# x stored as rows of 16 KB and moved by one transfer per batch; two of GpSimd's lag products put later

**Profiler page.** The page is one execution under the profiler, slowest core; times in us unless marked ns, Lnnn a source line. Parts: engine busy times, 40 slices in busy tenths (PEclk is TensorE's granted clock), DMA queues, the critical chain, the costliest instruction groups (busy, mean ns, idle before and its releaser), DMA issues.

```text
span 1123.8 us, 11525 instructions
## 1 busy us (share of the span) xinstructions
PE 849.2 (76%) x3813; PEld 357.9 (32%) x3813; DVE 807.3 (72%) x1046; ACT 517.0 (46%) x1014; POOL 553.7 (49%) x357
## 2 busy tenths in 40 slices
PE   5588045577685589798689878888788888878887
PEld 3244022365582323243112211111111111114466
DVE  0223779976563333338899999999999999994365
ACT  0137141118425266557455555555555444444621
POOL 0000646753001000001599999999999999981100
PEclk8799568668655599989555766755656656669876
DMA  9900000070010000000111101100110110000001
GB/s 224 184 1 1 0 1 0 0 164 1 1 57 1 0 1 1 1 1 19 37 26 41 32 15 36 41 24 18 41 39 13 30 41 24 17 1 1 1 15 27
DMA packets 28248, 33.08 MB, mean 29 GB/s; under 512 B 10142, under 2 KB 27550, under 8 KB 27678
## 3 DMA queue, kind: packets, MB, share of 16 engines
q1 hardware_dynamic: 28190, 32.36, 13.0%
HBM read 17.57 MB, written 1.20 MB: 17 GB/s over the span
## 4 chain that ended last, share of the span: by engine, by line
PE 34%; DVE 30%; issue 13%; ACT 10%; POOL 7%; SPq 3%; DMA 2%; DVEq 0%; ACTq 0%; POOLq 0%
DVE pair_arrays L1579 12%; DVE pair_arrays L1563 5%; ACT pair_arrays L897 4%; PE PS L750 3%; POOL pair_arrays L1243 3%; PE PS L722 3%; PE PS L576 3%; PE PS L732 2%; PE PS L842 2%; PE PS L512 2%; DMA big<-in_x 2%; DVE pair_arrays L1385 2%; PE PS L483 2%; ACT PS L897 2%; SPq L360 2%
## 5 line engine op out<-in xcount | busy, mean ns | idle before, releaser
L1243 POOL TENSOR_TENSOR pair_arrays<-pair_arrays 128x736 f32<-128x736 f32 x192 | 332.4, 1747 | 25.1 <-DVE pair_arrays L1579 24.8
L897 ACT ACTIVATE PS<-PS,A_negative 128x368 f32<-128x368 f32 x384 | 191.6, 538 | 127.8 <-PE PS L732 127.2
L1579 DVE TENSOR_TENSOR_SCAN pair_arrays<-PS,scan_carry,pair_arrays 128x368 f32<-128x368 f32 x256 | 236.5, 965 | 0.7 <-ACT PS L897 0.4
L750 PE MATMUL PS<-pair_arrays,weights 128*32 128x368 f32 x768 | 137.2, 734 | 2.2 <-POOL pair_arrays L1243 2.2
L1205 POOL TENSOR_TENSOR big<-pair_arrays 128x1104 f32<-128x1104 f32 (+15 forms) x32 | 60.5, 1910 | 154.0 <-DVE pair_arrays L1339 118.3
L1563 DVE TENSOR_TENSOR pair_arrays<-pair_arrays,PS 128x736 f32<-128x736 f32 x144 | 128.9, 895 | 8.1 <-PE PS L722 7.9
L1579 DVE TENSOR_TENSOR_SCAN pair_arrays<-PS,pair_arrays 128x368 f32<-128x368 f32 x128 | 110.4, 905 | 2.3 <-ACT PS L897 2.3
L722 PE MATMUL PS<-spread_rows,token_weights 96*128 96x368 bf16 x192 | 65.9, 437 | 37.6 <-DVE pair_arrays L1563 23.8
L1251 POOL TENSOR_TENSOR pair_arrays<-pair_arrays,token_weights 128x736 f32<-128x736 f32 x48 | 84.0, 1751 | 18.4 <-ACT token_weights L897 18.4
L722 PE MATMUL PS<-pair_arrays,token_weights 96*128 96x368 bf16 x192 | 72.3, 475 | 24.6 <-DVE pair_arrays L1563 19.1
L1264 POOL TENSOR_TENSOR pair_arrays<-big 128x368 f32<-128x368 f32 x24 | 18.8, 806 | 133.0 <-PE PS L652 133.0
(11 more groups left out here) (190 smaller groups left out, 1272.8 us busy)
## 6 DMA issues: line engine op xcount, KB each, us to landing
big<-in_x SPq DMA_DIRECT2D x8, 1024.0 KB, 21.1
big<-decay_rows SPq DMA_DIRECT2D x4, 1104.0 KB, 16.4
spread_rows<-pair_arrays SPq DMA_DIRECT2D x96, 46.0 KB, 1.9
pair_arrays<-pair_arrays SPq DMA_DIRECT2D x96, 46.0 KB, 1.9
spread_rows<-big SPq DMA_DIRECT2D x48, 46.0 KB, 1.9
pair_arrays<-big SPq DMA_DIRECT2D x48, 46.0 KB, 1.9
weights<-in_wts SPq DMA_DIRECT2D x1, 2204.0 KB, 22.3
big<-in_wexp SPq DMA_DIRECT2D x1, 1536.0 KB, 7.6
```

The costliest lines, as they stand in the source:

```text
L750: last = nc.tensor.matmul(PS[r:r + DB, seg % 2, 0:G], w("ysel")[:, (i // 2) * DB:(i // 2 + 1) * DB], hcbuf[t % NRING][:, h, :], start=Fals ...
L897: return nc.scalar.activation(o, i, fn, **kw)
L1243: nc.gpsimd.tensor_tensor(hcbuf[t % NRING], hbuf[t % NRING], c4(seg).unsqueeze(1).to_broadcast([128, 2, G]), ALU.mult).then_inc(s("hc_read ...
L1579: nc.vector.tensor_tensor_scan(hbuf[t % NRING][:, h, :], PS[:, 4 + 2 * (t % 2) + h, 0:G], bx[t % NRING][:, h, :], carry[:, a:a + 1] if k e ...
```

**Timings so far.**

- median of 3 runs: 1122.75 us (1122.41 to 1123.51)
- the profiled execution's own time: 1125.62 us
- its span: 1123.8 us
- granted TensorE clock, mean: 0.714
- PE busy: 849.2 us (76%)
- DVE (VectorE) busy: 807.3 us (72%)
- ACT (ScalarE) busy: 517.0 us (46%)
- POOL (GpSimd) busy: 553.7 us (49%)
- transfer big<-in_x: x8, 1024.0 KB each, median 21.1 us from issue to landing
- transfer weights<-in_wts: x1, 2204.0 KB, 22.3 us from issue to landing
- chain of waits, shares of the span: PE 34%, DVE 30%, issue 13%, ACT 10%, POOL 7%, SPq 3%, DMA 2%

**Computes.**

```python
h = tokens(x)                     # x: (4, 64, 128, 64); patches of 16 along T, rfft, times W.T
h = concat([h, txt], axis=1)      # (4, 1101, 64)
h = h + gated_memory(layernorm(h))    # first stage after the tokens, below
h = h + experts(layernorm(h))
h = h + mamba(layernorm(h))
h = h + routed_mlp(layernorm(h))

def gated_memory(x):              # per batch; step over the tokens
    q, k, v = x @ Wq + bq, (x @ Wk + bk) / 8, x @ Wv + bv
    i, f, o = split(x @ Wg + bg)
    log_i, log_f = 10 * tanh((i + input_bias) / 10), -softplus(f)
    def step(M, n, m):
        m1 = max(log_f + m, log_i)
        i_s, f_s = exp(log_i - m1), exp(log_f + m - m1)
        M = f_s[:, None] * M + i_s[:, None] * (v[:, None] * k[None, :])
        n = f_s * n + i_s * k
        h = sigmoid(o) * (M @ q) / max(abs(n @ q), 1e-6)
    out = all h
    return out / rms(out) * norm_scale
```

**Patch.** Outside the kernel, x is now stored as (4, 128, 4096), so that a partition's part of a batch lies in one row of 16 KB, and one transfer per batch reads it. The order of the transfers stays: the weights and the text behind the first batch. GpSimd multiplies products 0 and 2 (pair 0, lags 0 and 1) once q and k of pair 0 are there; products 1 and 3 (pair 1) wait until all q, k and v are there and VectorE has written both exponents. The product of v and the input factor still follows the first four. TensorE, which still takes product 1 before product 2, waits for three products there.

```diff
@@ -354,10 +354,8 @@
         @block.sync
         def _(sp):
             sp.dma_start(P1.rearrange("p a t -> p (a t)")[:, 0:NOG * 128 + OG * PATCH], wdft).then_inc(s("w_dft_in"), 16)
-            xv = x.rearrange("b c (m h r) v -> b h c m (r v)", h=2, r=RH)
             for b in range(B):
-                for hh in range(2):
-                    sp.dma_start(xs[half(hh), b, 0:NP_].rearrange("c m r v -> c m (r v)"), xv[b, hh]).then_inc(s(f"x_in{b}"), 16)
+                sp.dma_start(xs[:, b, 0:NP_].rearrange("c m r v -> c (m r v)"), x[b]).then_inc(s(f"x_in{b}"), 16)
                 if b == 0:
                     sp.dma_start(W_[:, :], wts).then_inc(s("w_in"), 16)
                     sp.dma_start(txt_sb[:, :].rearrange("t (b d) -> t b d", b=B),
@@ -414,7 +412,7 @@
 
             def tokens_pe(b):
 
-                pe.wait_ge(s(f"x_in{b}"), 32)
+                pe.wait_ge(s(f"x_in{b}"), 16)
                 for i, (m0, nm) in enumerate(((0, 8), (8, 8), (NP_, 1))):
                     if nm == 1:
                         pe.wait_ge(s("x_pad"), b + 1)
@@ -476,7 +474,7 @@
             for n in range(NL):
                 lag, p = n // NPAIR, n % NPAIR
                 size = CG * (L - lag)
-                pe.wait_ge(s("lag_prod"), n + 1)
+                pe.wait_ge(s("lag_prod"), 3 if n == 1 else n + 1)
                 if n >= NPAIR:
                     pe.wait_ge(s("lag_read"), n - 1)
                 for k in range(NG):
@@ -904,7 +902,7 @@
 
             def pad(b):
 
-                act.wait_ge(s(f"x_in{b}"), 32)
+                act.wait_ge(s(f"x_in{b}"), 16)
                 for hh in range(2):
                     ins = f(xs[half(hh), b, NP_], xs[64:128, b, NP_ - 1, RH - 1:RH, :].to_broadcast([64, RH, V]), ACT.Copy)
                 ins.then_inc(s("x_pad"), 1)
@@ -1196,18 +1194,27 @@
                 nc.gpsimd.memset(dend[:, :, 0:1], 0.0).then_inc(s("dend_ready"), 1)
                 pool.wait_ge(s("dend_ready"), 1)
 
-            pool.wait_ge(s("qkv_ev"), 3 * NGR)
-            pool.wait_ge(s("tok_ps"), 4)
-            for n in range(NL):
+            def lag_product(n):
+
                 lag, p = n // NPAIR, n % NPAIR
                 if n >= 4:
                     pool.wait_ge(s("lag_ps"), n - 3)
                 nc.gpsimd.tensor_tensor(prod[n % 4][:, 0:NC * (L - lag)].rearrange("p (c r) -> p c r", r=L - lag),
                                         chunks(q_[:, p, :])[:, :, lag:L], chunks(k_[:, p, :])[:, :, 0:L - lag],
                                         ALU.mult).then_inc(s("lag_prod"), 1)
-                if n == 3:
-                    pool.wait_ge(s("factors"), 2)
-                    nc.gpsimd.tensor_tensor(v_, v_, li, ALU.mult).then_inc(s("iv_ready"), 1)
+
+            pool.wait_ge(s("tok_ps"), 4)
+            pool.wait_ge(s("qkv_ev"), 2 * NG)
+            lag_product(0)
+            lag_product(2)
+            pool.wait_ge(s("qkv_ev"), 3 * NGR)
+            pool.wait_ge(s("exponents"), 2)
+            lag_product(1)
+            lag_product(3)
+            pool.wait_ge(s("factors"), 2)
+            nc.gpsimd.tensor_tensor(v_, v_, li, ALU.mult).then_inc(s("iv_ready"), 1)
+            for n in range(4, NL):
+                lag_product(n)
                 if n == NL // 2:
                     forward_decays()
             pool.wait_ge(s("lag_read"), NL)
@@ -1745,7 +1752,8 @@
     wd[0:OG * 2 * NF, 0:NOG * 128] = wo.reshape(NOG, OG * 2 * NF, 128).transpose(1, 0, 2).reshape(OG * 2 * NF, NOG * 128)
     for i in range(OG):
         wd[i * 2 * NF:(i + 1) * 2 * NF, NOG * 128 + i * PATCH:NOG * 128 + (i + 1) * PATCH] = dft
-    return {"x": f["x"], "txt": f["txt"], "wdft": wd, "wts": wts, "wexp": wexp, "bn": bn}
+    rows_of_x = f["x"].reshape(B, C, NP_, 2, RH * V).transpose(0, 3, 1, 2, 4).reshape(B, 2 * C, NP_ * RH * V)
+    return {"x": rows_of_x, "txt": f["txt"], "wdft": wd, "wts": wts, "wexp": wexp, "bn": bn}
 
 
 # ---- launch: one core ----
```

**Predicted.** It took transfers to set the pace in the first stretch, and VectorE and GpSimd hindering each other on SBUF operands in the second. 1122.75 - 13.3 - 6.4 gave about 1103 us, with 1097 to 1109 holding it 8 times in 10.

**Outcome.** New time over old: 0.9782, so faster.

The changed kernel takes 1098.84 us (median of 4 runs, 1098.04 to 1100.24) against 1123.13 us before (median of 4, 1122.41 to 1125.11). The ratio is 0.9782, 95% interval 0.9765 to 0.9799: about 24 us faster.

| stretch | before | after | difference |
|---|---|---|---|
| start to the layer norm's first matmul | 50.96 | 32.03 | -18.93 |
| start to VectorE's chain over the gates (first stretch) | 118.55 | 97.25 | -21.30 |
| from there to the denominators' first matmul | 37.62 | 31.66 | -5.96 |
| from the chain's start to the first lag matmul (second) | 43.48 | 38.30 | -5.18 |
| from there to the end (third) | 961.77 | 960.35 | -1.42 |

What follows compares the result with a forecast made beforehand.

Steps and rivals of the forecast that it cites:

- the lag products: Second stretch, VectorE's chain: two products moved into evictions, two behind the exponents, shorten it by 8.6 us; 6.4 us remain.
- the place: First stretch, up to the layer norm: transfers set the pace and every later step waits; 13 to 14 us off.
- the reason for the rate: Transfers of x: rows of 1 KB give about 195 GB/s, the weights' long rows 350, so x might go at 350.
- x's term: First stretch: x at 350 GB/s lands near 24 us, layer norm starts near 37 instead of 50.96; 13.3 us in the sum.
- that argument: Second stretch: VectorE and GpSimd take turns on SBUF operands, so moving four products of some 2.1 us leaves 6.4 us gained.

**Why the prediction was right, and where its steps were off.**

The forecast of 1103 us, in a range of 1097 to 1109, was for a gain of about 20 us: 13.3 from faster transfers of x and 6.4 from the lag products. The kernel took 1098.84 us, 24.3 less than before.

**The main cause.** Before the change each transfer of x wrote 64 partitions, and x came in at some 195 GB/s; TensorE's second batch (batch 1) waited for it until 36.39 us. With 128 partitions per transfer x comes in at over 400 GB/s, the second batch is there at 20.51 us, and the layer norm starts 18.93 us earlier, at 32.03. With x's transfers changed alone the kernel took 1106.51 us beside 1122.69.

**Right: the place.** The transfers did set the time of the layer norm's start, and every later step moved with it.

**Wrong: the reason for the rate.** The forecast said that x moved at 195 GB/s because of its rows of 1 KB, since the weights with their long rows went at 350. The weights differ from x in a second thing: they go to all 128 partitions in one transfer. One transfer per batch to 128 partitions moved 348 GB/s in rows of 1 KB (1101.64 us); long rows in transfers of 64 partitions moved about 215 GB/s (1112.92 us); eight transfers of 1 MB to all 128 partitions moved over 400 on the mean (1099.08 us). So the partitions per transfer carry most of the gain, and the length of the rows the step from 348 to over 400. That the time still fell into the range is in this part luck: the change lengthened the rows and widened the transfers at once, and the kernel with long rows that still moved 64 partitions at a time lay outside the range, at 1112.92 us, though it had the new order of the lag products.

The Trainium skill has this: "SBUF — State Buffer", section "Door 1: The DMA port swizzle", says that 64 partitions in one half reach only 8 of 16 ports, for at most some 218 GB/s, and all 128 reach 16, for 436. The runs agree, with about 215 and some 420 GB/s on the mean; single slices of 2.75 us read up to 238 and 478. That ports are the reason, no run here shows.

**Mis-sized: x's term, 13.3 forecast, 18.93 measured at the layer norm.** The forecast took 350 GB/s from two slices in which the weights moved, but x's slow transfers moved in them too, so they are no measure of a peak. It had batch 1's matmuls begin near 24 us, take as long as before, and the layer norm follow 3 us behind them. At over 400 GB/s they begin at 20.98, 3 us sooner, when TensorE is done with batch 0. They also take 7.91 us, at a granted clock of 1.00 (2.4 GHz throughout), in place of 9.62 at 0.83 (1.2 GHz in part), which the forecast left out. In the three executions in which TensorE had idled some 7 us before them they took 9.6 to 10.4 us, and 7.9 to 8.0 in the five in which it had idled 1.4 us or less. The layer norm then follows 3.14 us behind them, as forecast, in place of 4.95: before, ScalarE's move of batch 1 had stood behind its pad of batch 2 until 47.84, 1.8 us after the matmuls' end. The 18.93 is one pair of executions: in two others with the same transfers of x the layer norm started at 33.55 and 33.69, a gain of some 17.3.

**Nearly right: the lag products, 6.4 forecast, 5.2 to 6.0 measured.** VectorE's chain, up to the writing of both exponents, took 24.6 us before because its operations on SBUF took turns with four products of GpSimd; with GpSimd idle it takes 16.2, by the trace 8.4 shorter, for 8.6 forecast. Then the late products and the product of v meet the denominators' scans (an operation of 1.31 us became 5.75), which costs 2.4 us, for 2.1 forecast, and 5.96 us are left at the denominators' first matmul. Another 0.8 us is lost just behind it: these twelve matmuls, 5.86 us at a granted clock of 0.74 before, take 6.64 at 0.57 now (both a mix of 1.2 and 2.4 GHz). With the order changed alone the kernel took 1117.67 us beside 1122.69.

"SBUF — State Buffer" of the Trainium skill, section "Who interferes with whom", says that a VectorE instruction with two SBUF inputs contends with a GpSimd instruction that reads SBUF, and that contention there is for an exclusive lock. The traces agree that such instructions slow each other: an operation of VectorE with two inputs in SBUF takes 4.65 us beside GpSimd, 2.46 without, and evictions that read PSUM stay at 0.60. That a lock is the reason, no run here shows.

**Forecast but not seen in the time.** Half of that argument was the putting off of the two products of pair 1 (1 and 3) until VectorE had written its exponents. With that wait alone taken out, the denominators came 1.85 us later, and the kernel still took 1099.88 us against 1098.84, with intervals that overlap. What shows is the early start of products 0 and 2: with x's transfers changed and no product moved, the kernel took 1106.51 us.

**What to carry to other kernels.**

Before a low rate of a transfer is put down to its rows, compare all that differs from a fast one: here the partitions that one transfer writes mattered far more than rows of 1 or 16 KB, and one transfer over all 128 partitions was the repair. When two engines take turns, moving work helps where the other engine is idle or reads something else: here it was the products moved beside evictions from PSUM that showed in the time. A stretch won is checked again at the end: 1.85 us at the denominators could not be found in the kernel's time.

**What the runs showed of the hardware that was not expected.**

Short rows cost far less than writing only half of the partitions: with all 128 written, rows of 1 KB moved 348 GB/s against some 420 with rows of 16 KB; with 64 at a time, rows of 16 KB moved about 215. With rows of 1 KB SyncE was held at its issues, 33.8 us for the last six transfers of x before the change and 17.0 us for the last three with 128 partitions, and 1.7 us for three with rows of 16 KB. The holding did not set the rate: with rows of 16 KB to 64 partitions SyncE was held 4.7 us for the last six transfers, and x still moved at about 215 GB/s.
